# Routing stage: bias rows of the output projection added by transfers, slots' tokens and the first gathers ahead of the probabilities

**Trace summary.** The page is one execution under the profiler, slowest core; times in us unless marked ns, Lnnn a source line. Parts: engine busy times, 40 slices in busy tenths (PEclk is TensorE's granted clock), DMA queues, the critical chain, the costliest instruction groups (busy, mean ns, idle before and its releaser), DMA issues. The chain is left out here.

```text
span 1867.4 us, 30349 instructions
## 1 busy us (share of the span) xinstructions
PE 1396.8 (75%) x10245; PEld 783.8 (42%) x10245; DVE 1302.6 (70%) x2158; ACT 767.8 (41%) x1459; POOL 510.8 (27%) x325
## 2 busy tenths in 40 slices
PE   0365128746999999999999914359549999999993
PEld 0344013311433444444444301034537777777772
DVE  7976889987877888888888457885534444444441
ACT  4474002330666777777777700011203333333331
POOL 4000114653333434333200002324112333233321
PEclk9987558875999999999999965565569999999997
DMA  4002003779466676767554332001547887888865
GB/s 142 1 1 82 0 1 103 223 229 209 113 190 183 183 216 180 205 187 206 141 106 78 113 113 62 28 1 57 198 196 261 261 269 262 272 286 267 261 171 135
DMA packets 112867, 289.02 MB, mean 155 GB/s; under 512 B 19566, under 2 KB 54126, under 8 KB 102650
## 3 DMA queue, kind: packets, MB, share of 16 engines
q1 hardware_dynamic: 89154, 205.74, 35.7%
q0 software_dynamic: 22592, 79.70, 15.6%
q10 hardware_dynamic: 1056, 2.79, 0.5%
HBM read 201.17 MB, written 92.08 MB: 157 GB/s over the span
## 5 line engine op out<-in xcount | busy, mean ns | idle before, releaser
L1281 ACT ACTIVATE pT<-p 128x512 f32<-128x512 f32 x800 | 421.6, 607 | 173.8 <-PE p L1183 171.5
L1255 DVE TENSOR_REDUCE mxa<-p 128x1 f32<-128x512 f32 x640 | 409.3, 681 | 102.9 <-PE p L1165 102.8
L1165 PE MATMUL p<-ks,qs 96*128 96x512 bf16 x640 | 254.1, 400 | 30.8 <-DMA vs<-d_v 29.1
L1183 PE MATMUL p<-qs,ks 128*128 128x512 bf16 x640 | 246.2, 385 | 31.5 <-DMA qs<-nmT 19.9
L1201 PE MATMUL p<-pT,vs 128*32 128x128 f32 (+1 forms) x2560 | 207.5, 442 | 1.0 <-ACT pT L1281 1.0
L1786 PE MATMUL p<-x,w 128*128 128x256 bf16 x1728 | 191.6, 273 | 0.0
L1786 PEld LDWEIGHTS p<-x,w 128*128 128x128 bf16 x1728 | 169.1, 98 | 23.4
L1757 POOL DMA_INDIRECT d_acc<-yo,slot_row x54 | 86.7, 1606 | 311.5 <-DMA d_acc<-yo,slot_row 248.5
L1865 DVE SCALAR_TENSOR_TENSOR sg<-p,b,sg 128x256 f32<-128x256 f32 x108 | 52.2, 483 | 121.3 <-ACT sg L1831 121.2
L1201 PEld LDWEIGHTS p<-pT,vs 128*32 128x32 f32 x2560 | 67.1, 109 | 153.1 <-issue 110.3
L1136 POOL CAST xT<-xT 128x2048 bf16<-128x2048 f32 x24 | 45.3, 1887 | 303.4 <-PE p L1201 292.2
(11 more groups left out here) (335 smaller groups left out, 2189.5 us busy)
## 6 DMA issues: line engine op xcount, KB each, us to landing
w<-d_w SPq DMA_DIRECT2D x18, 2048.0 KB, 8.5
d_w<-xT POOLq DMA_DIRECT2D x24, 1024.0 KB, 6.5
shared<-d_w SPq DMA_DIRECT2D x9, 2048.0 KB, 8.2
w<-d_w SPq DMA_DIRECT2D x18, 1024.0 KB, 7.4
xT<-in_w1T POOLq DMA_DIRECT2D x16, 1024.0 KB, 10.8
qs<-d_q SPq DMA_DIRECT2D x192, 80.0 KB, 3.6
ks<-d_k SPq DMA_DIRECT2D x192, 80.0 KB, 3.6
d_v<-xT SPq DMA_DIRECT2D x20, 512.0 KB, 4.4
```

Source lines behind the costliest of these rows:

```text
L1165: mm = pe.matmul(out, qs[u][0:STACK, h, q], ks[u][0:STACK, h, 0:512], start=True, stop=True)
L1183: mm = pe.matmul(out, ks[u][:, h, k], qs[u][:, h, 0:512], start=True, stop=True)
L1255: dve.tensor_reduce(mxa[u][:, h, qt:qt + 1], bank, AX.X, ALU.max, negate=True).then_inc(s_mfree, 1)
L1281: act.activation(dst, ps[:, second_bank(c, s)], ACT.Exp).then_inc(s_p, 1)
```

**Old kernel.**

- time, median of 3 runs: 1871.68 us (1866.7 to 1874.78)
- profiled execution: own time: 1869.23 us
- profiled execution: span: 1867.4 us
- busy: PE, PEld: 1396.8 us (75%), 783.8 us (42%)
- busy: DVE, ACT, POOL: 1302.6 us (70%), 767.8 us (41%), 510.8 us (27%)

**Reference program.**

```python
ctx = einsum('bhqk,bkhd->bqhd', probs, V).reshape(bsz * tgt, H)
r2, cb2, n2 = _chunk_decompose(ctx)          # chunks of 64 rows, int4, bias cb2 per chunk
out = (r2 @ WO + cb2 @ o_weight.T).reshape(-1, H)[:n2] + o_bias
h = h + out.reshape(bsz, tgt, H)
# ffn on x = layernorm(h); its result is added to h
logits = x @ gate_w.T + gate_b
top_vals, top_idx = top_k(logits, 2)
routing = softmax(top_vals)
for e in range(8):
    y = glu(x @ w1[e].T + b1[e])
    out = out + (y @ w2[e].T + b2[e]) * sum(routing * (top_idx == e), axis=-1)[:, None]
```

**Change tried.** The bias matmul is gone. VectorE's bias rows (10 per batch) are stored to DRAM by SyncE, and GpSimd issues two transfers per batch that read each row for 64 partitions and add it into the residual tile `hs`. VectorE adds the scaled products to `hs`, which GpSimd did. The slot matmuls are split in two: token and lane first, the probability's three parts after; two of the three weightings stand between, one behind the indices. GpSimd gathers the first three units' rows in the routing stage, into tiles that hold quantized weights before (`wTq`). The residual is copied to DRAM batch by batch and no longer at once.

```diff
         d_acc = dram("d_acc", (TOK + P, L))
+        d_bias = dram("d_bias", (B, COMPS, 2, L))
...
+        xg = [wTq[c][:].rearrange("p i o -> p (i o)").rearrange("p (q x) -> p q x", q=UNIT // P) for c in range(RING)]
+
+        def gather(pool, n):
+
+            for q in range(UNIT // P):
+                j = UNIT // P * n + q
+                pool.indirect_dma_start(xg[n % RING][:, q], None, d_x2, bass.IndirectOffsetOnAxis(slot_token[:, j:j + 1], 0)
+                                        ).then_inc(s_xg[n % RING], 16)
...
+            def put_bias(b):
+                sp.wait_ge(s_bt, b + 1)
+                sp.dma_start(d_bias[b].rearrange("c h l -> (c h) l"), Bt[:, b % 2]).then_inc(s_bout[b % 2], 16)
+
+            put_bias(0)
             for b in range(2, B):
                 sp.wait_ge(s_q, b - 1)
                 load_inverses(sp, b)
+                put_bias(b - 1)
...
             for b in range(B):
+                if b == 0:
+                    put_bias(B - 1)
                 sp.wait_ge(s_xl, COMPS * (b + 1))
                 sp.dma_start(d_x2[b * T:(b + 1) * T].rearrange("(c p) l -> p c l", p=P),
                              xb[:, b % 2].rearrange("p c s l -> p c (s l)")).then_inc(s_x2[b % 2], 16)
-            sp.dma_start(d_acc[0:TOK].rearrange("(t p) l -> p t l", p=P), hs[:]).then_inc(s_acc, 16)
+                sp.dma_start(d_acc[b * T:(b + 1) * T].rearrange("(c p) l -> p c l", p=P),
+                             hs[:, b * COMPS:(b + 1) * COMPS]).then_inc(s_acc, 16)
...
                     quant.gpsimd(pool, b, xT[:, b])
-                elif what == "o":
-                    for r in range(b * COMPS, (b + 1) * COMPS):
-                        pool.wait_ge(s_o, r + 1)
-                        pool.tensor_tensor(hs[:, r], hs[:, r], ot[:, r % COMPS], ALU.add).then_inc(s_h2, 1)
-                else:
+                    pool.wait_ge(s_bout[b % 2], 16 * (b // 2 + 1))
+                    for half in range(2):
+                        pool.dma_start(hs[half * CHUNK:(half + 1) * CHUNK, b * COMPS:(b + 1) * COMPS],
+                                       d_bias[b, :, half].partition_broadcast(CHUNK), accum_op=ALU.add
+                                       ).then_inc(s_badd[b % 2], 16)
+                elif what == "n":
                     for r in range(b * COMPS, (b + 1) * COMPS):
                         pool.wait_ge(s_xh, r + 1)
                         pool.tensor_tensor(xb[:, b % 2, r % COMPS, 1], xn[:, r % COMPS], xb[:, b % 2, r % COMPS, 0],
                                            ALU.subtract).then_inc(s_xl, 1)
+            for n in range(2):
+                pool.wait_ge(s_x2[n], 8 * B)
+            pool.wait_ge(s_tok, 1)
+            for n in range(RING):
+                gather(pool, n)
...
                 for i in range(IT):
-                    pe.matmul(ps[:, r % 2], qF[:, b % 2, i, c * P:(c + 1) * P], wTq[3][:, i],
-                              start=i == 0, stop=i == IT - 1)
-                pe.wait_ge(s_bt, b + 1)
-                pe.matmul(ps[:, 2 + r % 2], sel[:, c], Bt[:, b % 2], start=True, stop=True).then_inc(s_omm, 1)
+                    mm = pe.matmul(ps[:, r % 2], qF[:, b % 2, i, c * P:(c + 1) * P], wTq[3][:, i],
+                                   start=i == 0, stop=i == IT - 1)
+                mm.then_inc(s_omm, 1)
...
-            pe.wait_ge(s_place, 1)
-            for n in range(PAIRS):
-                mm = pe.matmul(ps[:, 2, 0:NS * COLS], lane_is[:, n], col_is[:, n].rearrange("p s c -> p (s c)"),
-                               start=n == 0, stop=n == PAIRS - 1)
-            mm.then_inc(s_token, 1)
+            for k, cols in enumerate((slice(0, 2), slice(2, NS))):
+                pe.wait_ge(s_place, k + 1)
+                for n in range(PAIRS):
+                    mm = pe.matmul(ps[:, 2 + k, 0:(cols.stop - cols.start) * COLS], lane_is[:, n],
+                                   col_is[:, n, cols].rearrange("p s c -> p (s c)"), start=n == 0, stop=n == PAIRS - 1)
+                mm.then_inc(s_token, 1)
...
                     if b >= 2:
-                        dve.wait_ge(s_omm, COMPS * (b - 1))
+                        dve.wait_ge(s_bout[b % 2], 16 * (b // 2))
                     dve.wait_ge(s_bmm, b + 1)
                     dve.tensor_tensor(Bt[:, b % 2], ps[0:NB, 6], bias[:], ALU.add).then_inc(s_bt, 1)
...
                     for r in range(b * COMPS, (b + 1) * COMPS):
                         dve.wait_ge(s_omm, r + 1)
-                        if b >= 1:
-                            dve.wait_ge(s_h2, r - COMPS + 1)
-                        chain(dve.scalar_tensor_tensor(ot[:, r % COMPS], ps[:, r % 2], quant.gtok[:, r:r + 1], swrow[:, 1],
-                                                       ALU.mult, ALU.mult))
-                        dve.tensor_tensor(ot[:, r % COMPS], ot[:, r % COMPS], ps[:, 2 + r % 2], ALU.add).then_inc(s_o, 1)
+                        dve.scalar_tensor_tensor(ot[:, r % COMPS], ps[:, r % 2], quant.gtok[:, r:r + 1], swrow[:, 1],
+                                                 ALU.mult, ALU.mult).then_inc(s_o, 1)
+                        if r % COMPS == 0:
+                            dve.wait_ge(s_badd[b % 2], 32 * (b // 2 + 1))
+                        dve.wait_ge(s_o, r + 1)
+                        dve.tensor_tensor(hs[:, r], hs[:, r], ot[:, r % COMPS], ALU.add).then_inc(s_h2, 1)
...
+            one_hot = col_is[:, :, NS - 1]
+            chain(dve.tensor_tensor(one_hot, col_no[:].unsqueeze(1).broadcast_to([P, PAIRS, COLS]),
                                     pairs_col.broadcast_to([P, PAIRS, COLS]), ALU.is_equal))
             for k in range(TOPK):
                 tiles = slice(k * TILES, (k + 1) * TILES)
-                chain(dve.tensor_tensor(col_is[:, tiles, 0], col_is[:, tiles, 1],
+                chain(dve.tensor_tensor(col_is[:, tiles, 0], one_hot[:, tiles],
                                         tile_no[:].unsqueeze(2).broadcast_to([P, TILES, COLS]), ALU.mult))
-            for n in range(3):
-                chain(dve.tensor_tensor(col_is[:, :, 2 + n], col_is[:, :, 1],
-                                        pparts[:, n].unsqueeze(2).broadcast_to([P, PAIRS, COLS]), ALU.mult))
-            chain(dve.tensor_scalar(col_is[:, :, 1], col_is[:, :, 1], my_lane[:], None, ALU.mult))
+            chain(dve.tensor_scalar(col_is[:, :, 1], one_hot, my_lane[:], None, ALU.mult))
             dve.tensor_tensor(lane_is, lane_no.unsqueeze(1).broadcast_to([P, PAIRS, P]),
                               slf[:].rearrange("p k t -> p (k t)").unsqueeze(2).broadcast_to([P, PAIRS, P]),
                               ALU.is_equal).then_inc(s_place, 1)
+
+            def weighted(n):
+                return dve.tensor_tensor(col_is[:, :, 2 + n], one_hot,
+                                         pparts[:, n].unsqueeze(2).broadcast_to([P, PAIRS, COLS]), ALU.mult)
+
+            chain(weighted(0))
+            chain(weighted(1))
+            chain(dve.tensor_scalar(no_row[:], my_lane[:], float(TOK + P), None, ALU.add))
             dve.wait_ge(s_token, 1)
-            found = ps[:, 2, 0:NS * COLS].rearrange("p (s c) -> p s c", s=NS)
+            found = ps[:, 2, 0:2 * COLS].rearrange("p (s c) -> p s c", s=2)
             chain(dve.tensor_scalar(idf, found[:, 1], -float(P), None, ALU.add))
             chain(dve.scalar_tensor_tensor(idf, found[:, 0], float(P), idf, ALU.mult, ALU.add))
-            chain(dve.tensor_scalar(slot_token[:], idf, 0.0, None, ALU.max))
-            chain(dve.tensor_scalar(no_row[:], my_lane[:], float(TOK + P), None, ALU.add))
+            dve.tensor_scalar(slot_token[:], idf, 0.0, None, ALU.max).then_inc(s_tok, 1)
+            weighted(2).then_inc(s_place, 1)
             chain(dve.tensor_scalar(empty, found[:, 0], 0.0, None, ALU.is_equal))
             chain(dve.scalar_tensor_tensor(slot_row[:], empty, no_row[:], idf, ALU.mult, ALU.add))
-            chain(dve.tensor_copy(slot_prob[:], found[:, 2]))
-            chain(dve.tensor_tensor(slot_prob[:], slot_prob[:], found[:, 3], ALU.add))
-            chain(dve.tensor_tensor(slot_prob[:], slot_prob[:], found[:, 4], ALU.add))
+            dve.wait_ge(s_token, 2)
+            shares = ps[:, 3, 0:3 * COLS].rearrange("p (s c) -> p s c", s=3)
+            chain(dve.tensor_copy(slot_prob[:], shares[:, 0]))
+            chain(dve.tensor_tensor(slot_prob[:], slot_prob[:], shares[:, 1], ALU.add))
+            chain(dve.tensor_tensor(slot_prob[:], slot_prob[:], shares[:, 2], ALU.add))
...
-            def gather(n):
-                c = n % RING
-                if n >= RING:
-                    pool.wait_ge(s_tx, Q * (n - RING + 1))
-                for q in range(Q):
-                    pool.indirect_dma_start(xg[c][:, q], None, d_x2, bass.IndirectOffsetOnAxis(slot_token[:, Q * n + q:Q * n + q + 1], 0)
-                                            ).then_inc(s_xg[c], 16)
-
-            gather(0)
-            gather(1)
-            pool.wait_ge(s_acc, 16)
```

(27 more changed lines are left out.)

**Predicted.** VectorE's program order was taken as the routing stage's path, waiting for TensorE in the output projection. 25 + 10.5 = 35 us gained, less 2 us for new waits; predicted 1,838 us, range 1,824 to 1,858.

**Effect.** New time over old: 0.9759, so faster.

The changed kernel takes 1825.32 us (median, 1819.54 to 1827.19) against 1869.19 us of the kernel before (median of four runs, the three of the table above and one more): ratio 0.9759, interval 0.9722 to 0.9796, a gain of 43.9 us. The profiled execution's span is 1823.5 us against 1867.4 us.

What follows compares the result with a forecast made beforehand.

Steps and rivals of the forecast that it cites:

- Rows: Output projection in the routing stage: without the bias matmul, 13 waits of VectorE for TensorE shrink from 31.2 us, gaining about 25 us.
- New waits: A cost of 2 us for waits that the change adds, taken off the summed gain of 35 us.
- End of routing: Tail of the routing stage: weightings leave the front of the slot matmuls and the gathers' wait shrinks, saving 10 to 11 us.
- the 2 us for ending the stage: Part of the 11.3 us estimated behind the token products at routing's tail: 2 us to end the stage.
- Residual copies: Copying the residual to DRAM batch by batch was claimed to be off the path; no size given.
- The forecast's rival: Accumulating transfers so slow that first and last batch each wait 18 us, giving about 1,872 us; no separate chance given.

**Why the gain was 44 us and not 34.**

The main cause was named rightly: the bias matmul on TensorE set the pace of the output projection's rows, on which VectorE's path waited. With that matmul alone put back, and its product read by nobody, the kernel took 1864.9 us against 1825.3 us: 40 of the 44 us. The time, 1825.3 us, lay in the range of 1,824 to 1,858 us, but only 1.3 us from its lower end, and by errors that partly cancelled: two gains were put too low by 6 and 9 us, a gain and a cost too favourably by 2 and 5 us. Step by step:

- *Rows, forecast 25 us, measured 31.0.* The forecast let a row be limited by 1.89 us of products against VectorE's 1.44 us, with about 0.5 us left of each of 13 waits. This step was mis-sized: 0.6 us were left in all. TensorE has two tiles ready before a batch's rows begin and makes only three during them, 3 x 1.89 = 5.7 us against VectorE's 5 x 1.44 = 7.2 us (they took 3.9 to 5.3 us, at a granted clock of 0.50 to 0.65); and the changed kernel hands the products' PSUM bank back after the first of VectorE's two operations.
- *Waits for the deviations, not in the forecast, 9.1 us.* ScalarE forms a batch's deviations behind its copies of the turned tiles of the batch before, and those wait for TensorE's transposes and logits. With bias matmuls these ran at a granted clock of 0.50, the 1.2 GHz level, and took 12.7 us; without, at 0.95 to 1.00, close to or at the 2.4 GHz level, and took 7.1 to 7.7 us in the same places. That ended two waits of 5.0 us. Both came back with the matmul.
- *New waits, forecast 2 us, measured 7.1.* The accumulating transfers had the time forecast: they landed in 8.7 to 17.8 us, and VectorE never waited for them. What cost was that GpSimd now waits for the stored bias rows before it subtracts: its five subtractions came later and overlapped in one block of 6.4 us, and VectorE's second copy of scales stood until the block ended (17.4 us for all eight copies instead of 6.9; the normalization in front of them gained 3.3 us). With only that order on GpSimd turned, the copies fell back to 2.23 us a pair and the 7.1 us were gone, of which 1.2 us came back as a wait for the last batch's transfer.
- *End of routing, forecast 10 to 11 us, measured 8.6.* The three weightings (7.3 us) came off the front as forecast. Behind the token products 11.3 us were estimated to the first transposes and 15.0 us measured: the 2 us for ending the stage left out GpSimd's six gathers, and from the second products to the first transposes it took 5.2 us. The forecast let the gathers land within its 11.3 us; the sixth landed 14.1 us behind the token products, and the stage ended behind it. With two gathers instead of six there the 15.0 us were 10.0 us, in one run. The end of routing put back as a whole made the kernel 12.0 us slower by medians and took 9.3 us more there in the trace.
- *Residual copies, forecast off the path: so they were.* The last was issued at 1289.6 us; the first scatter, which needs them, came at 1365.9 us.

So 31.0 + 9.1 + 7.3 + 1.3 - 7.1 = 41.6 us lie in the stage; another 0.7 us before it and 1.6 us behind it make the 43.9 us of the spans, and were not looked into.

The forecast's rival, transfers so slow that two batches wait 18 us each, did not happen.

**What to carry to other kernels.**

When TensorE paces a loop by a small extra matmul, count the whole loop: how many tiles are made ahead, and which later work of TensorE runs at the lower granted clock while the small matmul is there (here 12.7 us instead of 7.1 to 7.7). When an engine is given a new wait, look at what follows on that engine and at whom it will collide with when it runs later: here a wait on an idle GpSimd cost VectorE 7 us. And work that is moved ahead of a stage's end is only free up to the point where its engine becomes the last to finish; for GpSimd's gathers that point came 0.6 us after the last of them had landed.

**What the runs showed of the hardware.**

TensorE's clock did not follow how busy the profile shows it (the profile models the ends of matmuls). In the kernel before it was busy all of 1304 to 1318 us, and the granted clock was 0.50 (stretch, its length, then busy us of PE, PEld, DVE, ACT, POOL; granted clock; DMA share; GB/s):

```profile
1304.00:1318.00 14.00, 14.00 (x64) 12.66 (x63) 7.59 (x18) 4.69 (x9) 2.54 (x3) 0.50 0.00 1
```

So it was with the bias matmul put back. In the changed kernel the same transposes and logits followed twelve bf16 products in a row instead of products and bias matmuls by turns, and ran at 0.95 and, a batch later, at 1.00; the last batch's logits, which began after TensorE had been idle for 3.5 us, were at 0.50 again:

```profile
1253.00:1258.00 5.00, 4.77 (x13) 1.78 (x14) 4.61 (x8) 0.00 (x0) 0.00 (x0) 0.55 1.11 171
1258.00:1265.00 7.00, 6.76 (x60) 6.53 (x58) 6.18 (x17) 3.03 (x7) 0.00 (x0) 0.95 1.06 352
1275.00:1283.00 8.00, 7.76 (x69) 7.20 (x66) 7.54 (x19) 3.40 (x7) 0.00 (x0) 1.00 0.58 214
1286.00:1298.00 12.00, 10.85 (x52) 10.85 (x52) 0.00 (x0) 4.63 (x7) 3.20 (x3) 0.50 0.60 220
```

The Trainium skill, TensorE: Matmul & The Clock Gate, What's actually happening, says that a busy engine goes to 2.4 GHz; the 14.00 busy us at 0.50 do not agree, and the measurement decides. That the clock stayed down with the bias matmuls is shown by putting them back alone; why it did was not tried.

Two VectorE copies of 64 x 5 took 0.35 us with GpSimd idle, 2.23 us beside subtractions of 1.15 to 1.33 us that came one after another, and 7.46 us when the five overlapped in one block. The Trainium skill, SBUF — State Buffer, Who interferes with whom, states that a VectorE copy can take the pair of ports that it shares with GpSimd, and that whoever comes second is blocked fully until the other's instruction ends. The trace agrees where the copies took 1.1 us each and each ended with one subtraction. In the block it goes further: the second copy took 6.31 us and ended with the last of five subtractions, not with one. Why VectorE got in between the subtractions in the one case and not in the other, no run shows.

GpSimd's end of the routing stage (the DRAIN) came 0.6 us behind the landing of the last of its six gathers in each of three runs, about 3.3 us after it had issued that gather.
